# A graph layer whose rounds become one gathered and one dense block, with the count pairs between the products of both slots

## The chip, the cores and the metric

One core of one Trainium2 chip. The metric is the time of one execution in microseconds on the device. The kernel is written for the engines directly: PE (TensorE, matmuls), ScalarE (ACT), VectorE (DVE), GpSimd (POOL) and SyncE (SP) each run a program of their own, and semaphores order them.

## What is computed

x holds 6250 nodes of 256 values, src and dst are 106250 edges sorted by dst, there are L = 2 layers and K = 4 branches.

```python
row, col = (edge_index[0], edge_index[1])
z = x                                      # here relu(layernorm(x))
for l in range(L):
    logits = z @ envW[l] + envb[l]
    weights = jax.nn.softmax(logits / TAU, axis=-1)
    agg = _scatter_mean(z[col], row, N)
    combined = jnp.concatenate([agg, z], axis=-1)
    outputs = jnp.einsum('nd,kdo->nko', combined, W[l]) + z[:, None, :]
    z = jnp.einsum('nk,nko->no', weights, outputs)
    z = jax.nn.relu(z)
```

The kernel returns x plus the last z. The random part is agg: for each node, the mean of z over its in-edges, some 17 of them.

## The kernel before

**Blocks and slots.** The nodes form 49 blocks of 128. For one block and layer PE makes the logits (L1316), eight products with W of 512 columns (`product`, L1328; four with the turned z, four with the turned mean) and, ahead of that, the sum over the in-edges of the block. Work is pipelined by one: in the slot of a block PE makes this block's products and, between them, the sums of the next block. A slot begins with logits, ends with products 6 and 7, and has in it two turns through PE: of the mean (L1237) and of the next z (`turn_z`, L1231, which waits for VectorE's z_in).

**Two ways of summing.** For a *gathered* block, POOL fetches 128 rows of z per tile by an indirect DMA (L720) into a ring of 12 units of two tiles, a unit being free again once PE has used it; PE multiplies each tile by a one-hot matrix that VectorE compares (L871) and adds into PSUM (L1257, L1262). A block has about nine units. For a *dense* block, a table of counts (128 sources x 128 destinations for each of the 49 blocks, one byte each) takes the place of the edges: ScalarE turns four blocks of counts at a time into floats, into one of two halves of `stage` (`fill_stage`, L1057, 13 per block), and PE multiplies them by z, which lies in SBUF whole (`zp`; `group_sum`, L1295 and L1297). A fill waits until PE has left its half of `stage`, PE waits for the fill.

**Building the tables.** A dense block's table is made in layer 0 from 13 pairs of windows of edges: VectorE compares the windows with counters (`window_keys`, L911 and L914), PE multiplies the two comparisons (`window_pair`, L1308), and ScalarE moves the result to bytes in `counts_sb` (`move_pair`, L1069). Pairs come in group 0 (seven) and group 1 (six). There is one buffer of keys, in two halves: the next group may be written when ScalarE has seen the last pair of the group before (s_keyfree). ScalarE stores the finished table to DRAM in layer 0 (L1081), and loads it in layer 1 (L1088, 25 blocks of it and then 24).

**Rounds.** With PER_ROUND = 2 and DENSE_AT = 1 a round has three slots, 16 rounds a layer: the *first slot* (products of a gathered block, sums of the next gathered one; in layer 0 also the six pairs of group 1, behind turn_z), the *dense slot* (sums of a dense block, and eight units of the round's next gathered block between its groups), and the *rest slot* (products of the dense block, the last unit, and the seven pairs of group 0 for the next round, behind turn_z). That makes 33 gathered and 16 dense blocks. Between the layers the results, split into a high and a low part, are read back into zp in seven groups. The order on each engine is the order in which the code is written; the slots are `sparse_slot` and `dense_slot` on PE and the loops over k on VectorE and ScalarE.

Of the kernel before, what the change touches and what calls it, by code (L numbers as in the profile page):

```python
# [23 lines left out]
PER_ROUND = 2  # L24
DENSE_AT = 1
WIN = 5
PAIRS_IN = (7, 6)
FIRST_GROUPS = 4
# [10 lines left out]
def gnn_kernel(nc, x, src, dst, W, envW, envb, out):  # L39
# [12 lines left out]
    assert SPARSE + DENSE == NB and L == 2 and TAIL < P and DENSE_AT == PER_ROUND - 1  # L52
# [18 lines left out]
    assert WPB % 2 == 0 and sum(PAIRS_IN) == WPAIRS and len(PAIRS_IN) == PER_ROUND and 2 * KEYS <= 512  # L71
    assert WINS <= HALF and E >= P
# [6 lines left out]
    assert 1 <= DENSE_AT < PER_ROUND  # L79
# [23 lines left out]
    with ctx:  # L103
# [13 lines left out]
        lo_w = sb("lo_w", [P, WINS], F16)  # L117
# [122 lines left out]
        with edge_ctx:  # L240
# [20 lines left out]
            win_base = parts[:, 0:WINS]  # L261
# [11 lines left out]
            turn_row = turn_ps[0:1, :, :, :].rearrange("o a c n -> o (a c n)")[:, 0:WINS]  # L273
# [7 lines left out]
            compared = ed("compared", [PR, CH, 2, WINS])  # L281
# [49 lines left out]
            with nc.Block() as block:  # L331
# [41 lines left out]
                def _(pool):  # L373
# [15 lines left out]
                    nc.gpsimd.memset(ones_col[:], 1.0).then_inc(s_const, 1)  # L389
                    nc.gpsimd.memset(ones_row, 1.0).then_inc(s_const, 1)  # L390
# [3 lines left out]
                    count_up(win_base, KEYS, WINS, SPARSE * WPB * KEYS).then_inc(s_const, 1)  # L394
# [186 lines left out]
                def _(pe):  # L581
# [20 lines left out]
                    for c in range(WC):  # L602
                        for i in range(CH):
                            for h in range(2):
                                pe.matmul(win_ps[0][0:WP, c:c + 1], compared[:, i, h, of_block(c)],
                                          ones_col[0:PR, :], start=(i == 0 and h == 0), stop=(i == CH - 1 and h == 1))
# [8 lines left out]
                    pe.wait_ge(s_first, 1)  # L615
                    for c in range(WC):
                        pe.matmul(turn_row[:, of_block(c)], first_f[:, c:c + 1], ident[0:WP, 0:WP], start=True, stop=True)
                    for i in range(2):
                        pe.wait_ge(s_winf, i + 1)
                        for c in range(WC):  # L620
                            mm = pe.transpose(win_ps[i][:, of_block(c)], win_f[i][:, c, :], ident[0:WP, 0:WP])
# [22 lines left out]
        with main_ctx:  # L644
# [4 lines left out]
            win_key = mb("win_key", [P, 2 * max(PAIRS_IN), KEYS], BF16)  # L649
# [41 lines left out]
            GROUP_AT = {(DENSE_AT + 1 + g) % ORDER: g for g in range(PER_ROUND)}  # L691
            AHEAD = [g for g in range(PER_ROUND) if DENSE_AT + 1 + g < ORDER]
# [3 lines left out]
            def build_at(k):  # L696
                return GROUP_AT[k] if k in GROUP_AT else None

            PAIR_FROM = [sum(PAIRS_IN[:g]) for g in range(PER_ROUND + 1)]
# [794 lines left out]
```

## Time and profile before

| what | value |
|---|---|
| median of 3 runs | 2441.84 us (2421.46 to 2447.53) |
| the profiled run, own time | 2433.21 us |
| its span | 2431.4 us |
| PE / VectorE / ScalarE busy, share of the span | 74% / 37% / 24% |
| POOL busy | 49% |
| mean granted clock of TensorE | 0.897 |
| gathers (1152 indirect DMAs) | 1151.7 us of POOL |

The span is shown from the first instruction. Busy times are sums over instructions; an engine's idle time stands with the instruction that ends it, and with what released it. "PEq", "ACTq" and "DVEq" are an engine's own sequencer, which is where a semaphore wait shows when the profile finds no later releaser. Busy time by stretch has one row per stretch of the span: its length, each engine's busy us with the number of its instructions (PE, its weight loads, VectorE, ScalarE, POOL), the granted clock of TensorE as a share of 2.4 GHz, the DMA engines' busy share and GB/s.

### The profile page before, as it was taken

The page shows a single profiled execution, that of the slowest core. Times are in us where ns is not written, and L with a number is a line of the kernel's source. Part 1 is how long each engine was busy: PE and PEld are TensorE (multiplying, and loading weights), DVE is VectorE, ACT ScalarE, POOL GpSimd, SP SyncE. Part 2 cuts the span into 40 slices and gives each one's busy share as a digit, 9 for nine tenths or more (in the row PEclk, how much of TensorE's full clock was granted, in tenths as well). Part 3 has the DMA queues.
Part 4 walks back from the last instruction along what each step waited for, and adds up shares of the span by engine and source line. Part 5 has one row for each costly group of instructions (what it writes and reads, how often), then busy time and mean ns, then how long its engine had stood idle before and what let it go on. Part 6 is the DMA issues. An engine that isn't in the chain of part 4 may idle for free. (4 is left out here: it accounts for less than half of the span.)

```text
span 2431.4 us, 35831 instructions
## 1 busy us (share of the span) xinstructions
PE 1796.7 (74%) x8534; PEld 1234.7 (51%) x8535; DVE 888.2 (37%) x2017; ACT 575.5 (24%) x1254; POOL 1196.9 (49%) x1193
## 2 busy tenths in 40 slices
PE   2158787777777768777787278888878888877888
PEld 2135554545555445555454155555555555555555
DVE  6644334444343444343443022332332333332232
ACT  3212322232323222322222011111111111111111
POOL 4654454554454454455442655555545455545443
PEclk9998888999898999998888588998899898988889
DMA  6754454554454454555446855555555555555553
GB/s 219 259 150 129 142 168 126 151 151 130 139 164 148 127 148 139 150 160 151 126 135 205 322 155 161 166 166 172 169 150 164 160 175 171 171 163 169 156 150 113
DMA packets 160202, 393.34 MB, mean 162 GB/s; under 512 B 36989, under 2 KB 61080, under 8 KB 160180
## 3 DMA queue, kind: packets, MB, share of 16 engines
q0 software_dynamic: 92544, 302.70, 43.2%
q10 hardware_dynamic: 33000, 59.36, 6.8%
q1 hardware_dynamic: 34636, 31.01, 4.1%
q8 instruction: 11, 0.18, 0.0%
q14 instruction: 11, 0.09, 0.0%
HBM read 347.61 MB, written 45.37 MB: 162 GB/s over the span
## 5 line engine op out<-in xcount | busy, mean ns | idle before, releaser
L720 POOL DMA_INDIRECT ring<-zp_dram,gather_idx x1152 | 1151.7, 1000 | 1159.2 <-PE agg_ps L1262 492.5
L1295 PE MATMUL agg_ps<-zp,stage 128*128 128x258 f32 x1568 | 508.2, 353 | 216.9 <-PEq L101 143.1
L1295 PEld LDWEIGHTS agg_ps<-zp,stage 128*128 128x128 f32 x1568 | 342.8, 219 | 317.3 <-issue 315.7
L1257 PE MATMUL agg_ps<-ring,onehot 128*128 x1248 | 424.5, 366 | 98.1 <-PEq L101 57.9
L1328 PE MATMUL mix_ps<-w_sb,turned_z 128*128 128x512 f32 x784 | 443.1, 671 | 5.9 <-issue 5.1
L1297 PE MATMUL agg_ps<-zp,stage 128*128 128x256 f32 x1568 | 438.8, 308 | 0.0
L1328 PE MATMUL mix_ps<-w_sb,turned_m 128*128 128x512 f32 x784 | 416.8, 637 | 1.1 <-PEq L101 0.2
L1057 ACT ACTIVATE stage<-counts_sb 128x512 fp32r<-128x512 uint8 (+1 forms) x416 | 244.7, 603 | 680.5 <-ACTq L101 646.4
L1297 PEld LDWEIGHTS agg_ps<-zp,stage 128*128 128x128 f32 x1568 | 342.0, 218 | 34.8 <-issue 34.7
L1262 PE MATMUL agg_ps<-ring,onehot 128*128 x1248 | 343.6, 299 | 19.4 <-issue 19.0
L1257 PEld LDWEIGHTS agg_ps<-ring,onehot 128*128 128x128 f32 x1248 | 253.7, 203 | 165.5 <-issue 163.7
L1262 PEld LDWEIGHTS agg_ps<-ring,onehot 128*128 128x128 f32 x1248 | 254.7, 204 | 65.9 <-issue 65.9
L948 DVE SCALAR_TENSOR_TENSOR mix<-mix_ps,wts,mix 128x256 f32<-128x256 f32 x392 | 188.8, 482 | 219.5 <-DVEq L101 175.0
L871 DVE TENSOR_TENSOR onehot<-nodes,dst_t 128x512 fp32r<-128x512 f32 (+1 forms) x396 | 216.1, 599 | 120.9 <-issue 102.4
L1328 PEld LDWEIGHTS mix_ps<-w_sb,turned_z 128*128 128x128 f32 x784 | 141.2, 212 | 60.1 <-issue 59.1
L1328 PEld LDWEIGHTS mix_ps<-w_sb,turned_m 128*128 128x128 f32 x784 | 137.2, 204 | 61.4 <-issue 60.3
L1069 ACT ACTIVATE counts_sb<-win_ps 128x490 uint8<-128x490 f32 x199 | 119.6, 601 | 111.0 <-ACTq L101 106.3
L922 DVE TENSOR_TENSOR z_in<-zp 128x256 f32 (+1 forms) x98 | 41.5, 423 | 274.3 <-issue 143.2
L942 DVE RECIPROCAL rsum<-ex 128x1 f32<-128x1 f32 x98 | 15.8, 161 | 317.6 <-DVEq L101 183.8
L1094 ACT ACTIVATE turned_z<-turn_ps 128x256 f32<-128x256 f32 x98 | 37.3, 380 | 396.5 <-ACTq L101 359.3
L1231 PE MATMUL turn_ps<-ident,z_in 128*128 128x128 f32 x196 | 43.8, 309 | 112.5 <-PEq L101 81.1
L931 DVE TENSOR_SCALAR mean<-agg_ps,rcnt 128x256 f32<-128x256 f32 x98 | 47.4, 484 | 203.2 <-DVEq L101 190.8
(156 smaller groups left out, 1035.6 us busy)
## 6 DMA issues: line engine op xcount, KB each, us to landing
ring<-zp_dram,gather_idx POOLq DMA_INDIRECT x1152
zp_dram<-zp SPq DMA_DIRECT2D x7, 1792.0 KB, 6.6
a_dram<-counts_sb ACTq DMA_DIRECT2D x16, 784.0 KB
zp_dram<-parts ACTq DMA_DIRECT2D x49, 256.0 KB
zp<-zp_dram SPq DMA_DIRECT2D x4, 1792.0 KB, 14.9
counts_sb<-a_dram ACTq DMA_DIRECT2D x17, 400.0 KB
parts<-in_x ACTq DMA_DIRECT2D x48, 128.0 KB
counts_sb<-a_dram ACTq DMA_DIRECT2D x16, 384.0 KB
```

The source lines that it names most:

```text
L720: pool.indirect_dma_start(out=ring[:, k, t, 0:2 * D].bitcast(F32), out_offset=None, in_=zp_dram[l], in_offset=bass.IndirectOffsetOnAxis(ap ...
L871: return nc.vector.tensor_tensor(onehot[:, place:place + units, :, :].rearrange("p u t n -> p (u t) n"), nodes[:].unsqueeze(1).to_broadcas ...
L931: nc.vector.tensor_scalar(mean[:], agg_ps[:, bank, 0:D], rcnt[:, bass.ds(blk, 1)], None, ALU.mult).then_inc(s_mean, 1)
L948: ins = nc.vector.scalar_tensor_tensor(out=mix[:], in0=mix_ps[i][:, k * D:(k + 1) * D], scalar=wts[:, i * (K // 2) + k:i * (K // 2) + k + ...
L1057: nc.scalar.activation(stage[:, g % 2, 0:n, :], counts_sb[:, g * STAGE:g * STAGE + n, :], ACT.Copy).then_inc(s_staged, 1)
L1069: nc.scalar.activation(counts_sb[:, :, at:at + 2 * WIN].rearrange("p c (v n) -> p c v n", n=WIN), two, ACT.Copy).then_inc(s_evac, 1)
L1231: mm = pe.transpose(turn_ps[:, 0, c, :], z_in[:, c * P:(c + 1) * P], ident[:])
L1257: mm = pe.matmul(agg_ps[:, bank, 0:D + 2], onehot[:, place, t, :], rows[:, :, D:2 * D + 2], start=place == 0 and t == 0, stop=True, skip_g ...
L1262: mm = pe.matmul(agg_ps[:, bank, 0:D], onehot[:, place, t, :], rows[:, :, 0:D], start=False, stop=True, skip_group_check=True)
L1295: pe.matmul(agg_ps[:, bank, 0:D + 2], stage[:, g % 2, i, :], zp[:, c, D:2 * D + 2], start=c == 0, stop=True, skip_group_check=True)
L1297: mm = pe.matmul(agg_ps[:, bank, 0:D], stage[:, g % 2, i, :], zp[:, c, 0:D], start=False, stop=True, skip_group_check=True)
L1328: mm = pe.matmul(mix_ps[i][:, :], (turned_z, turned_m)[what][:, c, :], w[:, i * HALF:(i + 1) * HALF], start=what == 0 and c == 0, stop=wha ...
```

## The change

PER_ROUND is 1 and DENSE_AT 0, so a round is a dense slot and a rest slot, and 24 rounds take 25 gathered and 24 dense blocks; the tiles gathered per layer go from 576 to 432. All 13 pairs of the next table are built within two slots: pairs 0 to 3 of group 0 at the end of the dense slot, 4 to 6 between products 0 to 3 of the rest slot, then group 1, two pairs between products 4, 5 and turn_z, four behind. VectorE builds group 0's keys in the dense slot and group 1's in the rest slot. In layer 1 a table is one load of 784 KB, issued in the rest slot and waited for ahead of fills 0 and 1. The setup makes lists of 624 windows (104 x 6), not 416 (104 x 4), compares in BF16, and builds the whole first table before the rounds. ScalarE reads back four groups of zp and SP three (FIRST_GROUPS), and PE waits for each where it is used.

```diff
-PER_ROUND = 2
-DENSE_AT = 1
+PER_ROUND = 1
+DENSE_AT = 0
-FIRST_GROUPS = 4
+FIRST_GROUPS = 3
-        lo_w = sb("lo_w", [P, WINS], F16)
+        lo_w = sb("lo_w", [P, WINS], U8)
-            compared = ed("compared", [PR, CH, 2, WINS])
+            compared = ed("compared", [PR, CH, 2, WINS], BF16)
...
+            SOON = 4
+            BETWEEN = 2
...
                                 take_logits(l)
-                                if build:
-                                    g = GROUP_AT[k]
-                                    of = dn1 if k > DENSE_AT else dn
-                                    window_keys(of, g, 0)
+                                if dense:
+                                    compare_next(sparse_block(dve, r, 1), 0)
+                                elif first:
+                                    window_keys(dn1, 1, 0)
                                 take_weights()
+                                if dense:
+                                    compare_next(sparse_block(dve, r, 1), 1)
                                 if first and k:
                                     split()
-                                if build:
-                                    window_keys(of, g, 1)
+                                if first:
+                                    if dense:
+                                        window_keys(dn1, 0, 0)
+                                    window_keys(dn1, k, 1)
...
-                    def load_counts(dn, i):
-                        a, b = i * SHARE, min((i + 1) * SHARE, NB)
+                    def load_counts(dn):
+                        act.dma_start(counts_sb[:].rearrange("p c n -> p (c n)"),
+                                      a_dram[bass.ds(dn, 1), :, :].rearrange("o p e -> p (o e)")).then_inc(s_ald, 16)
...
                     def group_sum(l, g, bank):
                         take(pe, s_staged)
+                        if l:
+                            last = min((g + 1) * STAGE, NB) - 1
+                            if g == 0 or last // LOAD > (g * STAGE - 1) // LOAD:
+                                pe.wait_ge(s_zload[last // LOAD], 16)
...
+                    def sparse_slot(l, k, head):
                         bank = bank_of(k)
                         build = l == 0
                         logits_of(l)
                         product(0)
+                        if build:
+                            window_pair(SOON)
                         product(1)
+                        if build:
+                            window_pair(SOON + 1)
                         turn_mean()
+                        product(2)
+                        if build:
+                            for j in range(SOON + BETWEEN, PAIRS_IN[0]):
+                                window_pair(j)
+                        product(3)
...
+                        take(pe, s_Tm)
+                        product(4)
+                        if build:
+                            window_pair(0)
+                        product(5)
+                        if build:
+                            window_pair(1)
                         turn_z()
...
                         product(6).then_inc(s_agg, 1)
+                        if build:
+                            window_pair(2)
+                            window_pair(3)
                         product(7)
...
                     def dense_slot(l, r, dn):
...
                         product(6).then_inc(s_agg, 1)
+                        if l == 0:
+                            window_pair(0)
+                            window_pair(1)
                         product(7)
+                        if l == 0:
+                            for j in range(2, SOON):
+                                window_pair(j)
                         return head
```

PE, the rest slot of layer 0 from behind the last unit to the next slot's logits, before. L1231 is the turn of z, L1308 the pairs (two matmuls each), L1328 the products, L1316 the logits.

```order
L1231 MATMUL turn_ps<-ident,z_in 128x128 x2
L1308 MATMUL win_ps<-win_key,win_lo 128x245 x4
L1328 MATMUL mix_ps<-w_sb,turned_m 128x512
L1308 MATMUL win_ps<-win_key,win_lo 128x245 x4
L1328 MATMUL mix_ps<-w_sb,turned_m 128x512
L1308 MATMUL win_ps<-win_key,win_lo 128x245 x6
```

PE, the same place in the changed kernel; L1365 is a product, L1345 a pair, L1264 the turn of z.

```order
L1365 MATMUL mix_ps<-w_sb,turned_m 128x512
L1345 MATMUL win_ps<-win_key,win_lo 128x245 x2
L1365 MATMUL mix_ps<-w_sb,turned_m 128x512
L1345 MATMUL win_ps<-win_key,win_lo 128x245 x2
L1264 MATMUL turn_ps<-ident,z_in 128x128 x2
L1365 MATMUL mix_ps<-w_sb,turned_m 128x512
L1345 MATMUL win_ps<-win_key,win_lo 128x245 x4
L1365 MATMUL mix_ps<-w_sb,turned_m 128x512
L1345 MATMUL win_ps<-win_key,win_lo 128x245 x4
```

Seven pairs stood behind the turn of z; now two stand ahead of it and four behind.

PE, the passage from the dense slot (last products with the turned mean) into the rest slot of layer 0 in the changed kernel; L1353 is the logits, L1270 the turn of the mean. Before, no pair stood here.

```order
L1334 MATMUL agg_ps<-zp,stage 128x256
L1365 MATMUL mix_ps<-w_sb,turned_m 128x512
L1345 MATMUL win_ps<-win_key,win_lo 128x245 x4
L1365 MATMUL mix_ps<-w_sb,turned_m 128x512
L1345 MATMUL win_ps<-win_key,win_lo 128x245 x4
L1353 MATMUL lg_ps<-envw_sb,turned_z 128x4 x2
L1365 MATMUL mix_ps<-w_sb,turned_z 128x512
L1345 MATMUL win_ps<-win_key,win_lo 128x245 x2
L1365 MATMUL mix_ps<-w_sb,turned_z 128x512
L1345 MATMUL win_ps<-win_key,win_lo 128x245 x2
L1270 MATMUL turn_ps<-ident,mean 128x128 x2
```

Pairs 0 to 3 came to the dense slot's end and 4 and 5 between the rest slot's first products.

VectorE, the rest slot of layer 0 in the changed kernel, between the logits and z_in: L936 and L939 are the two comparisons of the keys, L967 and L968 the weights, L994 and L996 the split of z_out.

```order
L936 REGISTER_ALU
L936 TENSOR_TENSOR win_lo<-lo,lo_w 128x512
L939 ISA
L939 TENSOR_TENSOR win_key<-key,key_w 128x4x245
L967 RECIPROCAL rsum<-ex 128x1
L968 TENSOR_SCALAR wts<-ex,rsum 128x5
L994 TENSOR_SCALAR parts<-z_out 128x256
L996 TENSOR_TENSOR parts<-z_out,parts 128x256
L936 REGISTER_ALU
L936 TENSOR_TENSOR win_lo<-lo,lo_w 128x1024
L939 ISA
L939 TENSOR_TENSOR win_key<-key,key_w 128x8x245
```

The places are those of before, but the first comparison now waits for pair 6 of the same slot, and the second half has 8 windows, not 10.

## Rows read from the trace of the kernel before

**Rows 1.** Busy time by stretch: length, engines' busy us (instructions), clock, DMA share, GB/s.

```profile
1324.77:1379.50 54.73, 20.10 (x63) 12.65 (x63) 7.87 (x20) 3.11 (x9) 29.31 (x31) 0.59 0.99 364
1379.50:1459.55 80.05, 54.52 (x246) 37.71 (x247) 17.95 (x45) 11.98 (x28) 40.70 (x43) 0.77 0.59 176
```

**Rows 2.** The same, layer 0: sums of 16 first, dense, rest slots; one rest slot.

```profile
sum 295.11, PE 251.23 PEld 152.97 DVE 183.62 ACT 75.30 POOL 172.49; mean PE 15.70 PEld 9.56 DVE 11.48 ACT 4.71 POOL 10.78
sum 600.36, PE 445.67 PEld 358.72 DVE 104.72 ACT 162.79 POOL 325.69; mean PE 27.85 PEld 22.42 DVE 6.55 ACT 10.17 POOL 20.36
sum 273.24, PE 190.87 PEld 94.42 DVE 200.81 ACT 95.62 POOL 64.96; mean PE 11.93 PEld 5.90 DVE 12.55 ACT 5.98 POOL 4.06
720.14:737.39 17.25, 12.62 (x48) 6.46 (x46) 12.65 (x25) 6.01 (x13) 6.15 (x5) 0.90 0.36 105
```

**Rows 3.** Layer 1: sums of 15 first, 15 dense, 16 rest slots; one dense, last rest.

```profile
sum 369.35, PE 254.06 PEld 150.98 DVE 103.77 ACT 32.95 POOL 213.85; mean PE 16.94 PEld 10.07 DVE 6.92 ACT 2.20 POOL 14.26
sum 453.63, PE 400.60 PEld 325.00 DVE 118.56 ACT 124.43 POOL 222.38; mean PE 26.71 PEld 21.67 DVE 7.90 ACT 8.30 POOL 14.82
sum 145.31, PE 141.81 PEld 74.18 DVE 62.85 ACT 24.80 POOL 45.52; mean PE 8.86 PEld 4.64 DVE 3.93 ACT 1.55 POOL 2.84
1548.93:1576.61 27.68, 24.73 (x156) 19.90 (x154) 6.96 (x17) 7.78 (x16) 14.91 (x16) 0.98 0.59 167
2409.65:2418.75 9.10, 8.66 (x30) 4.29 (x28) 3.93 (x12) 1.55 (x5) 0.00 (x0) 1.00 0.23 71
```

**Rows 4.** PE's groups by line: layer 0's rounds, then layer 1's from 1459.6.

```profile
L1295 PE MATMUL agg_ps<-zp,stage 128*128 128x258 f32 x784 | 256.5, 355 | 154.6 <-PEq L101 110.7 <-issue 31.1 <-ACT stage L1057 12.6
...
L1295 PE MATMUL agg_ps<-zp,stage 128*128 128x258 f32 x735 | 235.8, 350 | 52.3 <-issue 28.4 <-PEq L101 22.4 <-ACT stage L1057 1.4
```

**Rows 5.** Timeline of a dense slot of layer 0: start, us, engine, line, work.

```profile
688.08 0.41 PE L1297 MATMUL agg_ps<-zp,stage 128*128 128x256 f32 x1
...
695.40 1.15 ACT L1057 ACTIVATE stage<-counts_sb 128x512 fp32r<-128x512 uint8 x2 [8.28 <-ACTq L101]
...
696.18 0.36 PE L1295 MATMUL agg_ps<-zp,stage 128*128 128x258 f32 x1 [4.14 <-PEq L101]
```

**Rows 6.** POOL's timeline: first and last of 16 gathers; one in layer 1.

```profile
670.98 1.30 POOL L720 DMA_INDIRECT ring<-zp_dram,gather_idx  x1 [11.35 <-PE agg_ps L1262]
...
692.75 0.95 POOL L720 DMA_INDIRECT ring<-zp_dram,gather_idx  x1 [0.30 <-issue]
...
1922.01 0.95 POOL L720 DMA_INDIRECT ring<-zp_dram,gather_idx  x1 [0.30 <-issue]
```

**Rows 7.** Timeline of a rest slot of layer 0, then VectorE's groups of keys.

```profile
720.51 1.96 PE L1328 MATMUL mix_ps<-w_sb,turned_z 128*128 128x512 f32 x4
...
730.00 0.41 PE L1231 MATMUL turn_ps<-ident,z_in 128*128 128x128 f32 x2 [2.92 <-PEq L101]
...
735.90 0.37 PE L1308 MATMUL win_ps<-win_key,win_lo 128*128 128x245 bf16 x2 [0.53 <-PEq L101]
735.91 0.58 ACT L1069 ACTIVATE counts_sb<-win_ps 128x490 uint8<-128x490 f32 x1 [0.27 <-ACTq L101]
...
L914 DVE TENSOR_TENSOR win_key<-key,key_w 128x980 bf16<-128x980 f16 x32 | 37.5, 1172 | 0.0
L914 DVE TENSOR_TENSOR win_key<-key,key_w 128x1960 bf16<-128x1960 f16 x16 | 35.1, 2193 | 0.0
...
L911 DVE TENSOR_TENSOR win_lo<-lo,lo_w 128x1024 bf16<-128x1024 f16 x16 | 19.6, 1225 | 0.3
```

**Rows 8.** The half load of a table in the last rest slot, and DMA landings.

```profile
2413.43 0.37 ACTq L1088 DMA_DIRECT2D counts_sb<-a_dram  x1
...
xs<-in_x SPq DMA_DIRECT2D x4, 896.0 KB, 6.8
```

**Rows 9.** Setup: VectorE's window comparisons, and its wait for the first sums.

```profile
25.35 6.44 DVE L466 TENSOR_SCALAR compared<-win_edge,dst_f 105x416 f32<-105x416 f32 x8
...
L929 DVE TENSOR_SCALAR cnt<-agg_ps 128x1 f32<-128x1 f32 x1 | 0.2, 158 | 14.2 <-DVEq L101 14.2
```

More of the change, by code:

```diff
@@ L620, in _ @@
                         for c in range(WC):
[L621 removed]
+                            mm = pe.transpose(part(lists[i], c), win_f[i][:, c, :], ident[0:WP, 0:WP])
                     mm.then_inc(s_wturn, 1)
@@ new lines, in _ @@
+                            blk = block_of(act, r, dn, 0)
+                            if not first:
+                                fetch_x(blk)
+                            for g in range(2, 4):
+                                fill_stage(g)
+                            copy_mean()
+                            for g in range(4, 6):
+                                fill_stage(g)
+                            exps()
+                            for g in range(6, 8):
+                                fill_stage(g)
@@ new lines, in _ @@
+                            scale_z(l)
+                            for g in range(8, STAGES):
+                                fill_stage(g)
+                            copy_z()
+                            if first:
+                                take(act, s_ast, 16)
+                                for j in range(SOON):
+                                    move_pair(0, j)
+                            begin(l)
+                            if first:
+                                act.sem_inc(s_zkept, 1)
+                            else:
+                                finish(l, blk)
@@ new lines, in _ @@
+                            exps()
+                            scale_z(l)
+                            if first:
+                                finish(l, block_of(act, r, dn, 0))
+                                for j in range(2):
+                                    move_pair(1, j)
+                            copy_z()
+                            if first:
+                                for j in range(2, PAIRS_IN[1]):
+                                    move_pair(1, j)
+                                store_counts(dn1)
+                            else:
+                                take(act, s_ald, 16)
@@ L1211, in _ @@
+                            for g in range(2):
+                                fill_stage(g)
+                            begin(l)
+                            finish(l, blk)
                         blk = sparse_block(act, rounds, 0)
```

250 lines of the change are left out of this document (95 added, 155 removed).

## The prediction

> **What bounds the kernel now.** I read the busy time by stretch first, to see where the time lies: the passage between the layers takes 54.7 us of the span, the first round of layer 1 80.1 [rows 1]. Then the same view slot by slot. A round of layer 0 is a first slot of 18.44 us (295.11 over 16), a dense slot of 37.52 (600.36 over 16) and a rest slot of 17.08 (273.24 over 16), 73.0 together and 1168.7 in all, so the rounds begin at 156.1 [rows 1, 2]. In layer 1, leaving the first round out, these are 24.62 (369.35 over 15), 30.24 (453.63 over 15) and 9.08 (145.31 over 16), 63.9 together; behind the last of them, at 2418.75 of 2431.4, come 12.7 us of end [rows 3]. The reader should see there that PE is busy for most of every slot, and that the dense slot of layer 0 is the one with the most PE time lost: 37.52 us for 27.85 of work [rows 2].
>
> Next the groups of PE's lines, for what that loss is. Ahead of the first matmul of a group of counts (L1295) PE idles 154.6 us in layer 0, 9.66 per dense slot, and 52.3 us in the 15 later rounds of layer 1, 3.49 per slot [rows 4]. PE waits there for ScalarE's fills of the stage. The timeline of one dense slot (683.61 to 720.14) says why the fill is late, and it isn't ScalarE: PE's group 0 ends at 688.49, which frees half of the stage, but ScalarE, idle for 8.28 us, starts the fill only at 695.40, and PE idles 4.14 us [rows 5]. So PE's signal arrives about 7 us late. POOL's own timeline shows what runs at that time: gathers, from 670.98 to 693.70, one each 1.25 us; the first of them had waited 11.35 us for PE to free a place in the ring, so gathers do not limit anything themselves [rows 6]. They begin when the first slot frees its nine units, two gathers each, and the 18 last some 22 us, longer than the first slot of layer 0 (18.44), so they run over into the dense slot. In layer 1 the first slot lasts 24.62, the burst is over by 1922.96 and only shorter groups of gathers follow, ahead of a dense slot that starts at 1928.90 [rows 6]: there the idle time is a third. I read from this that late signals of PE go with long bursts of gathers. It is a correlation; the trace names no cause.
>
> **Part by part.** *Mix of blocks.* Per layer 16 rounds of (gathered, dense, gathered) become 24 rounds of (dense, gathered). Layer 0 and 1 lose their first slots, and get 8 dense and 8 rest slots more. Some 8 x 18 gathers less per layer cost nothing and save nothing directly, since POOL waits for PE already [rows 6].
>
> *Dense slot of layer 0.* Old mean 37.52. No burst of a first slot runs into it any more; the unit frees of the dense slot itself remain. Of 9.66 us of idle time per slot I keep 5.0: layer 1 has 3.49 [rows 4], and in layer 0 the first fills still stand behind moves and the store on ScalarE. That is -4.7. PE is busy 27.85 us of it here and 26.71 in the dense slots of layer 1, for the same instructions [rows 2, 3]; with fewer idle stretches I expect the clock of layer 1 and take that difference, -1.1. Added at its tail are pairs 0 to 3, four times 0.37 us of PE [rows 7], +1.5; the wait of pairs 2 and 3 for the moves of 0 and 1 (0.85 each, 0.58 and the 0.27 ahead of it [rows 7]) lies beside product 7. Sum 33.2. Bounds: 29.4 if the idle time falls to 1.3 a slot, 38.9 if nothing but the pairs changes (37.4 + 1.5). I stay between them, nearer to layer 1's row, as it is the row of a dense slot that no burst reaches. VectorE's keys of group 0 (under 7 us, twice the 3.4 us of the second half below) are hidden: it is busy 104.72 us in 16 dense slots [rows 2], 6.5 in 37.
>
> *Rest slot of layer 0.* Old: logits at 720.14, turn of z at 730.00 (9.9 us), then seven pairs to the next logits at 737.39 (7.4 us) [rows 2, 7]. New: three pairs of group 0 stand between the first products, and pair 6 is the last use of the keys' buffers; only then may VectorE write the keys of group 1. Pair 6 ends at about +4.9: logits 0.4 (720.14 to 720.51), three products of 0.98 (1.96 for two), the turn of the mean 0.4, three pairs of 0.37 [rows 2, 7]. VectorE then needs 0.6 (half of 1.23) + 1.17 for the first half of the keys, 1.23 + 2.19 for the second half [rows 7], and, as I estimate from the size of such steps, 0.5 for the weights, 0.8 to split z_out and 0.6 for z_in until PE can turn it: +12.0. PE's products 3 to 5 and the last unit lie beside that. Behind the turn stand four pairs, not seven, at 0.85 each: 7.4 - 2.6 = 4.8. Sum 16.9; I take 17.0, equal to the old one. Bounds: 16.3 if the weights are taken during the wait for the keys' buffers, 19 if PE's signal of pair 6 is 2 us late, as those in [rows 5] are. This wait is new; queued behind it on VectorE are the weights, so ScalarE's scaling and combine wait too.
>
> So T0, a round of layer 0, is 50.2, and 24 make 1205 where 16 made 1168.7.
>
> *Layer 1.* The dense slot now follows a rest slot, and those run at the full clock (1.00, 2.4 GHz) [rows 3], not a first slot in which PE waits (16.94 us busy of 24.62). One dense slot shows what it takes at 0.98: 27.68, against a mean of 30.24 [rows 3]. I take two thirds of that difference, -1.7. The table now comes as one load of 784 KB, issued on ScalarE's queue 3.8 us into the rest slot, as the half is now (2413.43 against 2409.65 [rows 3, 8]); 896 KB of x took 6.8 us to land [rows 8], so I estimate 6.7 for it: it lands at +10.5, the fill takes 0.6 [rows 5], and PE wants it at +10.6 (9.08, logits 0.5, one product 1.0). That is +0.6. Sum 29.1, bounds 27.4 (the fast row, the load hidden) and 31.5 (no clock gain, the load 1.2 late). The rest slot stays 9.1. T1 is 38.2; 24 make 917. FIRST_GROUPS and the new places of the waits for zp touch only the first round. Old rounds cost 63.9 each, 21.3 per block; new ones 19.1 per block.
>
> *Fixed parts.* Before the rounds the first table now has 13 pairs, not 7: 6 x 0.85 = 5.1, and the keys of both groups 2.4 more, since they must be used between; 7.5. Half as many windows again lengthen comparisons (6.44 us [rows 9], +3.2) and the lists' small steps (I allow +1.3); building the keys of 624 windows lies beside the wait of 14.2 us for the first sums [rows 9]. +12 in all, bounds +6 and +18: 168.1. The passage between the layers keeps 54.7, the end 12.7. The first round of layer 1 cost 80.05 against 63.9, 16.2 more [rows 1, 3], as it waits for the rows of zp; I keep 14 of it, since four groups rather than three are left to ScalarE and PE now waits for each group only where it is used.
>
> **Sum.** 168.1 + 24 x 50.2 + 54.7 + 24 x 38.2 + 14 + 12.7 + 1.8 (the profiled run's 2433.2 us less its span) = 2373. The profiled run is 0.4% under the median of the runs, 2441.8. T0 + T1 is 88.4; it would be even with 2433.2 at 90.9, and each us is worth 24.
>
> **The rivals.** *A. More than that.* If late signals go almost wholly when no burst follows a first slot, the dense slots come to 29.5 and 26.7 (30.24 - 3.49): T0 46.5, T1 35.8, 2226 us. For it: slots without a burst behind them show short idle times. Against: the second stall of a dense slot follows the units that the slot itself frees, and these stay.
>
> *B. Slower.* The late signals may have nothing to do with the first slot's burst: the nine units that each dense slot frees are 18 gathers again, so bursts fill the new dense slot as before. Then the dense slots keep 36.5 (with the pairs, one us less for the clock) and 30.8, T0 53.5, T1 39.9, 2493 us; with nothing gained at all, T0 55.9, 2550. It decides once the dense slot of layer 0 is over 35.7. For it: the correlation is all I have, and the idle time of 16 dense slots varies between slots of like bursts. The Trainium skill, SBUF — State Buffer, section "SBUF: two separate sides", states that the engines' ports and the DMA's are disjoint, so that neither slows the other; by that rule fewer gathers would give PE nothing, and this rival holds; the 8.28 us that ScalarE idled beside gathers speak against reading it so far.
>
> *C. The cover is too short.* In layer 0 VectorE's chain after the keys' wait ends at +14, not +12 (2421 us); or in layer 1 the single load is exposed by 3.6 us, not 0.6 (2445); both, 2493. For it: the load can no longer begin until the rest slot, where before a half was under way earlier.
>
> *D. Nothing gained.* Fewer rounds' first slots and more rounds' rest slots cancel: T0 + T1 at 90 to 92, 2410 to 2460.
>
> **Chances.** The forecast with its own range of 2340 to 2410: 0.42. A 0.12, B 0.20, C 0.20, D 0.06. About 1% is what a measurement of this kernel can tell from no change: 2417 to 2466. Faster: the forecast, A, and 0.04 of C, 0.58. Same: 0.13 of C, D, and 0.02 of B, 0.21. Slower: the rest of B and C, 0.21. The range takes the dense slot of layer 0 to either bound alone, 24 x 3.8 below and 24 x 5.7 above: 2280 to 2510. Out of it stay half of A and some of B.
>
> **What would show it.** Right: the dense slot of layer 0 near 33 with idle ahead of a group's first matmul near 5 us a slot, no gap of 4 us in its first third; the rest slots near 17 and 9; the dense slot of layer 1 near 29 with a clock above 0.9. Wrong: idle still near 9 (B); a wait of z's turn over 6 us in the rest slot, or ScalarE's first fill in layer 1 behind the load by 3 us (C); a start of rounds far from 168.

## The result and the profile after

The changed kernel takes 2482.87 us (median of 10 runs), the kernel before 2435.35 in the same runs: ratio 1.021, 95% interval 1.016 to 1.026. It is slower by 1.6 to 2.6%; 2373, faster, was forecast. 2482.87 lies inside the stated range of 2280 to 2510, but on the other side of no change. The profiled run of after took 2501.0 us, its span is 2499.0. The profiled runs of e2 and e4 below took 2453.7 and 2504.2 us and are slow ones of their kernels (medians 2429.0 and 2465.7), so their slots and waits below are somewhat long, while the ratios leave slow runs out.

Busy time by stretch, after: the sums of 24 dense and 24 rest slots of layer 0, of 24 dense and 24 rest slots of layer 1, then the passage between the layers and the first round of layer 1 (columns as in [rows 1]).

```profile
sum 816.37, PE 654.53 PEld 508.53 DVE 318.69 ACT 269.38 POOL 399.19; mean PE 27.27 PEld 21.19 DVE 13.28 ACT 11.22 POOL 16.63
...
sum 432.51, PE 328.89 PEld 163.77 DVE 233.72 ACT 190.77 POOL 36.20; mean PE 13.70 PEld 6.82 DVE 9.74 ACT 7.95 POOL 1.51
...
sum 783.69, PE 636.91 PEld 512.62 DVE 179.43 ACT 210.64 POOL 309.67; mean PE 26.54 PEld 21.36 DVE 7.48 ACT 8.78 POOL 12.90
...
sum 229.31, PE 213.61 PEld 108.67 DVE 95.99 ACT 39.62 POOL 69.12; mean PE 8.90 PEld 4.53 DVE 4.00 ACT 1.65 POOL 2.88
...
1411.89:1473.63 61.74, 23.78 (x63) 14.28 (x63) 7.87 (x20) 1.97 (x6) 34.41 (x36) 0.58 0.80 291
1473.63:1523.07 49.44, 37.49 (x182) 27.10 (x183) 10.77 (x27) 10.53 (x23) 19.84 (x21) 0.81 0.60 188
```

Against [rows 2, 3] and against the forecast:

| part | forecast | measured | difference to the forecast, us |
|---|---|---|---|
| start of the rounds | 168.1 | 163.0 | -5 |
| layer 0, dense slot | 33.2 | 34.02 (816.37 over 24) | +20 |
| layer 0, rest slot | 17.0 | 18.02 (432.51 over 24) | +24 |
| passage | 54.7 | 61.74 | +7 |
| layer 1, rounds with what the first costs more | 931 | 1013.0 (783.69 + 229.31) | +82 |

That is the 128 us by which the profiled run is over 2373. The largest part is the dense slot of layer 1: 32.32 in the mean of the 23 behind the first round, against 29.1.

Where PE idles, by its groups of lines: layer 0 (L1345 are the pairs, L1264 the turn of z), then layer 1 behind its first round.

```profile
L1332 PE MATMUL agg_ps<-zp,stage 128*128 128x258 f32 x1176 | 359.6, 338 | 75.3 <-PEq L101 66.5 <-ACT stage L1082 7.3 <-issue 1.0
...
L1345 PE MATMUL win_ps<-win_key,win_lo 128*128 128x245 bf16 x624 | 128.3, 313 | 91.6 <-PEq L101 66.0 <-issue 24.6
...
L1264 PE MATMUL turn_ps<-ident,z_in 128*128 128x128 f32 x96 | 20.2, 294 | 78.2 <-PEq L101 78.2
...
L1332 PE MATMUL agg_ps<-zp,stage 128*128 128x258 f32 x1127 | 347.4, 339 | 135.2 <-PEq L101 114.3 <-ACT stage L1082 11.6 <-issue 8.9
```

Ahead of the groups of counts PE waits 3.1 us a slot in layer 0 (9.66 before [rows 4], 5.0 forecast), but 5.9 in layer 1 (135.2 over 23; 3.49 before). And a wait has appeared that the forecast priced at nothing: 91.6 us, 3.8 a round, ahead of the pairs.

Timeline of one dense slot of layer 0 (947.31 to 983.48): ScalarE's store of the last finished table, PE at the slot's end, ScalarE's move of pair 0, VectorE's first step behind product 6, and the first and the last of 16 gathers.

```profile
948.37 0.34 ACTq L1106 DMA_DIRECT2D a_dram<-counts_sb  x1
...
974.94 0.59 PE L1345 MATMUL win_ps<-win_key,win_lo 128*128 128x245 bf16 x4
975.37 1.02 PE L1365 MATMUL mix_ps<-w_sb,turned_m 128*128 128x512 f32 x2
982.24 0.57 PE L1345 MATMUL win_ps<-win_key,win_lo 128*128 128x245 bf16 x2 [5.85 <-PEq L101]
...
981.25 0.58 ACT L1094 ACTIVATE counts_sb<-win_ps 128x490 uint8<-128x490 f32 x1 [8.30 <-ACTq L101]
...
979.88 0.16 DVE L954 TENSOR_SCALAR cnt<-agg_ps 128x1 f32<-128x1 f32 x1 [9.86 <-remote]
...
957.44 0.94 POOL L726 DMA_INDIRECT ring<-zp_dram,gather_idx  x1 [25.43 <-PE agg_ps L1295]
...
978.56 0.94 POOL L726 DMA_INDIRECT ring<-zp_dram,gather_idx  x1 [0.30 <-issue]
```

Pairs 0 and 1 end at 975.5. ScalarE, idle for 8.30 us, moves pair 0 only at 981.25, behind the last gather (979.5), and pair 2 waits for that place: 5.85 us. Before it moves pair 0 ScalarE also waits for the store of the last table, but that was issued at 948.37 and lands some 3 us later (3.3 us in the median), so it had long landed. VectorE is late too: product 6 ended at 975.1, its next step starts at 979.88. It is the late signal of [rows 5], behind gathers that the dense slot's own units have freed.

Timeline of a dense slot of layer 1 (1991.19 to 2023.39): ScalarE's queue at the start of its loop, the two fills that PE waits for, PE's last use of the half that the second fill writes, and PE's two waits.

```profile
1995.58 0.36 ACTq L1159 DMA_DIRECT2D out_x<-z_out  x1
1997.92 0.35 ACTq L1126 DMA_DIRECT2D parts<-in_x  x1
1998.40 1.15 ACT L1082 ACTIVATE stage<-counts_sb 128x512 fp32r<-128x512 uint8 x2 [5.13 <-ACTq L101]
...
2013.12 0.63 ACT L1082 ACTIVATE stage<-counts_sb 128x512 fp32r<-128x512 uint8 x1 [8.07 <-ACTq L101]
...
2006.78 0.28 PE L1334 MATMUL agg_ps<-zp,stage 128*128 128x256 f32 x1
...
1999.17 0.36 PE L1332 MATMUL agg_ps<-zp,stage 128*128 128x258 f32 x1 [2.18 <-PEq L101]
...
2013.90 0.36 PE L1332 MATMUL agg_ps<-zp,stage 128*128 128x258 f32 x1 [4.06 <-PEq L101]
```

The second wait is a late signal again: PE had left the half of the stage at 2007.06, and the fill starts at 2013.12. POOL was held up as well: PE had used the next units by 2008.98, POOL's last gather ended at 2011.71, and the next starts only at 2013.96. The first wait is something else: between the result's store and the fetch of x lie 2.3 us in which ScalarE goes from its loop's end to its start (some 1.2 us of them are reads of the round's plan, L682), and fill 2 stands behind that. Before, the same step lay ahead of the first slot, where no fill waited:

```profile
1908.68 0.36 ACTq L1138 DMA_DIRECT2D out_x<-z_out  x1
1910.97 0.35 ACTq L1105 DMA_DIRECT2D parts<-in_x  x1
```

Busy time of single slots of after: a dense slot of layer 0 with the wait and the rest slot behind it, a rest slot behind a dense slot without it, and the last dense slots of layers 0 and 1, where only 4 gathers run.

```profile
947.31:983.48 36.17, 27.05 (x163) 20.97 (x163) 13.38 (x24) 11.46 (x24) 17.49 (x16) 0.91 0.49 146
...
983.48:1001.66 18.18, 14.46 (x52) 7.53 (x51) 9.78 (x20) 7.71 (x16) 2.76 (x2) 0.81 0.15 43
...
414.07:430.40 16.33, 11.54 (x51) 5.96 (x51) 9.72 (x21) 8.23 (x18) 3.16 (x4) 1.00 0.33 94
...
1363.31:1391.98 28.67, 27.14 (x162) 21.05 (x163) 13.30 (x24) 11.29 (x24) 3.79 (x4) 0.94 0.23 74
2448.34:2474.93 26.59, 24.18 (x155) 19.43 (x154) 7.52 (x19) 8.79 (x18) 3.79 (x4) 1.00 0.17 51
```

So a slot without gathers is 5 to 6 us shorter than the mean, and the rest slot behind a wait runs at a granted clock of 0.81 and takes 1.85 us more than one at 1.00.

### The profile page after: what moved, and what is told of

Same layout as the page of the kernel before. It is cut to its first block and busy times, and to the rows that moved or that the text cites. A ratio compares the mean times of both kernels' runs of the same rounds, so it can differ in the third digit from the quotient of the medians.

```text
span 2499.0 us, 38276 instructions
## 1 busy us (share of the span) xinstructions
PE 1898.5 (76%) x9710; PEld 1335.9 (53%) x9711; DVE 932.2 (37%) x1977; ACT 762.0 (30%) x1585; POOL 944.5 (38%) x911
## 5 line engine op out<-in xcount | busy, mean ns | idle before, releaser
L726 POOL DMA_INDIRECT ring<-zp_dram,gather_idx x864 | 893.3, 1034 | 1468.6 <-PE agg_ps L1295 791.0
L1332 PE MATMUL agg_ps<-zp,stage 128*128 128x258 f32 x2352 | 723.6, 339 | 221.7 <-PEq L101 189.1
L1332 PEld LDWEIGHTS agg_ps<-zp,stage 128*128 128x128 f32 x2352 | 490.0, 208 | 371.5 <-issue 368.7
L1082 ACT ACTIVATE stage<-counts_sb 128x512 fp32r<-128x512 uint8 (+1 forms) x628 | 369.1, 603 | 914.4 <-ACTq L101 856.1
L1334 PE MATMUL agg_ps<-zp,stage 128*128 128x256 f32 x2352 | 630.7, 299 | 0.0
L1334 PEld LDWEIGHTS agg_ps<-zp,stage 128*128 128x128 f32 x2352 | 489.6, 208 | 46.6 <-issue 46.5
L1365 PE MATMUL mix_ps<-w_sb,turned_z 128*128 128x512 f32 x784 | 450.4, 670 | 2.8 <-PEq L101 2.4
L1365 PE MATMUL mix_ps<-w_sb,turned_m 128*128 128x512 f32 x784 | 411.4, 624 | 0.8
L1290 PE MATMUL agg_ps<-ring,onehot 128*128 x944 | 281.7, 326 | 28.5 <-issue 18.9
L1295 PE MATMUL agg_ps<-ring,onehot 128*128 x944 | 253.0, 295 | 4.6 <-issue 4.6
L1345 PEld LDWEIGHTS win_ps<-win_key,win_lo 128*128 128x128 bf16 x650 | 66.5, 111 | 282.4 <-issue 277.9
L1290 PEld LDWEIGHTS agg_ps<-ring,onehot 128*128 128x128 f32 x944 | 188.6, 200 | 49.8 <-issue 48.3
L973 DVE SCALAR_TENSOR_TENSOR mix<-mix_ps,wts,mix 128x256 f32<-128x256 f32 x392 | 188.9, 482 | 65.2 <-DVEq L101 35.4
L1345 PE MATMUL win_ps<-win_key,win_lo 128*128 128x245 bf16 x650 | 133.8, 313 | 100.2 <-PEq L101 71.1
L1295 PEld LDWEIGHTS agg_ps<-ring,onehot 128*128 128x128 f32 x944 | 190.1, 201 | 17.9 <-issue 17.9
L939 DVE TENSOR_TENSOR win_key<-key,key_w 128x980 bf16<-128x980 f16 x100 | 181.6, 1816 | 0.0
L1365 PEld LDWEIGHTS mix_ps<-w_sb,turned_z 128*128 128x128 f32 x784 | 138.6, 214 | 30.1 <-issue 29.1
L1365 PEld LDWEIGHTS mix_ps<-w_sb,turned_m 128*128 128x128 f32 x784 | 131.2, 198 | 43.0 <-issue 41.3
L936 DVE TENSOR_TENSOR win_lo<-lo,lo_w 128x512 bf16<-128x512 f16 x100 | 102.0, 1020 | 108.3 <-DVEq L101 103.8
```

What stands on the lines that cost most here:

```text
L726: pool.indirect_dma_start(out=ring[:, k, t, 0:2 * D].bitcast(F32), out_offset=None, in_=zp_dram[l], in_offset=bass.IndirectOffsetOnAxis(ap ...
L939: nc.vector.tensor_tensor(win_key[:, 2 * a:2 * b, 0:KEYS], key16[:].unsqueeze(1).to_broadcast([P, n, KEYS]), key_w[:, bass.ds(w, n)].unsqu ...
L973: ins = nc.vector.scalar_tensor_tensor(out=mix[:], in0=mix_ps[i][:, k * D:(k + 1) * D], scalar=wts[:, i * (K // 2) + k:i * (K // 2) + k + ...
L1082: nc.scalar.activation(stage[:, g % 2, 0:n, :], counts_sb[:, g * STAGE:g * STAGE + n, :], ACT.Copy).then_inc(s_staged, 1)
L1290: mm = pe.matmul(agg_ps[:, bank, 0:D + 2], onehot[:, place, t, :], rows[:, :, D:2 * D + 2], start=place == 0 and t == 0, stop=True, skip_g ...
L1295: mm = pe.matmul(agg_ps[:, bank, 0:D], onehot[:, place, t, :], rows[:, :, 0:D], start=False, stop=True, skip_group_check=True)
```

## The experiments

Theory G: PE's signals come late while POOL issues gathers back to back. Theory L: ScalarE's way back to its loop's start costs layer 1 some 2 us a round. Ratios are to the kernel before, run on the same chip. Slots are means over 24 of the profiled run, us:

| kernel | ratio (95%) | layer 0 dense, rest | layer 1 dense, rest |
|---|---|---|---|
| after | 1.021 (1.016-1.026) | 34.0, 18.0 | 32.7, 9.6 |
| e1 one unit under way | 1.125 (1.121-1.130) | 35.4, 17.3 | 39.4, 11.1 |
| e2 loop end moved | 0.996 (0.990-1.003) | 33.7, 18.0 | 30.9, 9.6 |
| e4 half the bytes | 1.012 (1.008-1.017) | 33.9, 18.0 | 32.4, 9.3 |
| e5 two units, loop end moved | 0.937 (0.933-0.942) | 28.1, 19.5 | 27.9, 11.5 |
| e8 pairs out of the dense tail | 1.010 (1.006-1.014) | 28.3, 24.3 | 32.6, 9.3 |
| e9 pause, loop end moved | 0.879 (0.873-0.885) | 27.3, 17.4 | 25.5, 9.4 |
| e10 two units | 0.963 (0.956-0.969) | 29.7, 18.1 | 30.8, 9.9 |
| e15 pause | 0.902 (0.897-0.906) | 28.3, 17.2 | 27.3, 9.3 |

**e1 and e3: one unit under way, in the changed kernel and in the one before.**

```diff
                                 ).then_inc(s_gath[l][k], 16)
+                            pool.wait_ge(s_gath[l][k], turn * (16 * UT) + 16 * UT)
```

> The changed kernel, but POOL waits until both gathers of a unit have landed before it issues those of the next. Theory G (PE's signals come late while gathers are issued back to back): the 4 to 6 us waits at +19 in the dense slots of layer 1 and at +29 in those of layer 0 go, the rest slots of layer 0 fall from 18.0 to about 16.4, T0 from 52.0 to 48, T1 from 41.8 to 39: about 2483 - 24 x 6.8 = 2320 us, unless nine units now take longer than a round of layer 1 (41 us), which would show as PE waiting for units. Rival (the lateness has nothing to do with gathers): the same waits, 2483 within 1%.

> The kernel before, with POOL paced as in e1. Theory G: the first and second waits of its dense slots (9.66 us a slot in layer 0, 3.49 in layer 1) go to under 3 and 1, so 16 x 6 + 15 x 2.5 = 130 us less, 2305, unless 18 units take longer than a round of layer 1 (64 us). Rival: no change, 2435.

Both kernels got slower, 1.125 and 1.431: a unit now takes some 6 us (e1's gathers below), and PE waits for units, 401.8 us in e1 and 1163.6 in e3. Both forecasts, 2320 and 2305, missed by this. But the waits in question went: 24.3 us ahead of all pairs, where after has 100.2 in all, and none at about +20 of layer 1's dense slots; those at +6, of the loop's end, stayed. The pace was wrong, the theory held.

```profile
629.45 1.90 POOL L726 DMA_INDIRECT ring<-zp_dram,gather_idx  x1 [3.47 <-POOLq L101]
631.64 0.95 POOL L726 DMA_INDIRECT ring<-zp_dram,gather_idx  x1 [0.30 <-issue]
636.70 0.94 POOL L726 DMA_INDIRECT ring<-zp_dram,gather_idx  x1 [4.11 <-POOLq L101]
...
L1346 PE MATMUL win_ps<-win_key,win_lo 128*128 128x245 bf16 x650 | 130.5, 306 | 24.3 <-PEq L101 21.2 <-issue 1.0 <-ACTq L1104 0.3
```

**e2: the end of ScalarE's loop moved.** The body from the fetch of x to the exponentials is `start_of`, the rest `rest_of`.

```diff
-                        with act.Fori(0, rounds) as r:
+                        start_of(zero, dense_no(act, zero))
+                        with act.Fori(1, rounds) as r:
...
+                            rest_of(was, dn, dn1)
+                            start_of(r, dn1)
...
+                        rest_of(was, dense_no(act, was), dense_no(act, rounds))
```

> The changed kernel, but ScalarE's loop over the rounds ends in the middle of the dense slot (behind the exponentials), not between the rest slot's result and fill 2. Theory L (in layer 1 fill 2 is late by ScalarE's way back to the loop's start, 2.3 us): the idle time at +5.5 of the dense slots of layer 1 falls from 2.3 to under 0.5, about 23 x 1.9 = 44 us less, 2440; the later wait at +19 stays. Rival (fill 2 is late because PE's signal of group 0 is): no change, 2483.

0.996 against 1.021, about 2429 us where after has 2483: theory L, and a little more than its 44 us. The later pair e9 and e15 shows the same between them, 25.5 and 27.3 in the dense slot of layer 1. Store and fetch are now 0.68 us apart, fill 2 starts 5.5 us into the slot, not 7.2, and the dense slot of layer 1 falls from 32.7 to 30.9.

```profile
1924.59 0.36 ACTq L1159 DMA_DIRECT2D out_x<-z_out  x1
1925.27 0.34 ACTq L1126 DMA_DIRECT2D parts<-in_x  x1
1925.74 1.15 ACT L1082 ACTIVATE stage<-counts_sb 128x512 fp32r<-128x512 uint8 x2 [3.02 <-ACTq L101]
```

**e4: half the bytes of each gather.**

```diff
-                                    out=ring[:, k, t, 0:2 * D].bitcast(F32), out_offset=None, in_=zp_dram[l],
+                                    out=ring[:, k, t, 0:D].bitcast(F32), out_offset=None, in_=zp_dram[l].rearrange("n (h d) -> (n h) d", h=2),
```

> The changed kernel, but each gather fetches rows of 1 KB, not 2 KB: as many gathers and rows, half the bytes (the low parts of z are left out of the gathered sums and the rows are others, so the result is another). If PE's signals are late by the bytes in flight, the waits at +19 and +29 shrink, 2400 or less; if by the number of gathers or rows, or by POOL's issuing, the waits and the time stay within 1% of 2483.

What it leaves out: the low parts of z are not gathered and the rows are others, so its result is another. 1.012; the slots are those of after within 0.3 us, and the waits stayed: 211.1 us ahead of groups (221.7 in after), 118.6 ahead of pairs (100.2). Bytes are not what makes the signals late.

**e5, e6, e7, e10: two or three units under way.** POOL waits for the landing of the unit before the last (e6: the one before that). e5 and e6 stand on e2, e7 on the kernel before, e10 on the changed one.

```diff
+                            if k >= 1:
+                                pool.wait_ge(s_gath[l][k - 1], turn * (16 * UT) + 16 * UT)
```

> e2 (ScalarE's loop end moved), and POOL waits for the landing of the unit before the last, so that two units (four gathers) are under way at most, three where its loop turns. In e1 a unit took 6.2 us; two under way should take some 3.3 each, 30 us for nine, under the round of layer 1 (40). Theory G (late signals go with many gathers issued back to back): the waits at +17 and +29 go without PE waiting for units, dense slots 30 and 27, rest slots of layer 0 16.5: 2429 - 24 x (3.5 + 1.5 + 3.5) = 2225 us. If fewer gathers under way are not enough, or the lateness sets in already with four, the time is that of e2, 2429.

> As e5 with three units (six gathers) under way at most. Theory G with a limit that builds up over many gathers: between e5 and e2, 2230 to 2430, which tells how many gathers it takes.

> The kernel before with two units under way at most. Theory G: its dense slots lose 5 to 6 us in layer 0 and 2.5 in layer 1, 2436 - 16 x 8 = 2310 us, if 18 units at some 3.3 us (59 us) fit into a round of layer 1 (64); if they do not, PE waits for units and the time rises. Rival (the lateness has nothing to do with gathers): 2436.

> The changed kernel with two units under way at most, ScalarE's loop end left where it is. The waits by theory G go as in e5, the 2.3 us at +5.5 of layer 1's dense slots stay: ratio to the kernel before 0.937 + 0.022 = 0.96, and against the kernel before with the same pace (e7, 0.950) about 1% slower. If the two effects lie beside each other, it is 0.94.

e5 0.937, e6 1.003 (0.999 to 1.008), e7 0.950 (0.943 to 0.957), e10 0.963. Two units take 6% off e2 and 5% off the kernel before; three change nothing. That says little of three: a gather lands some 3.5 us after its issue (the median in e1), so at one each 1.25 us about three are under way (an estimate), and a limit of six hardly binds. In e5 the dense slots lose 5.6 and 3.0 us, and 99.3 us remain ahead of the groups, of 182.3 in e2; the rest slots take 1.5 and 1.9 us more, and 2334 us is well over the 2225 that was expected. e5 and e10 differ by 0.025, as e2 and after do: the two effects add. The kernel before gains as well, 2370 us where 2310 was expected, but not by its waits ahead of groups: these fall from 154.6 to 119.1 us in layer 0 and rise from 62.2 to 135.0 in layer 1. That its waits have the same cause is not shown here; e12 below speaks for it. At the same pace the changed kernel is 1.3% slower than the one before (0.963, 0.950), as expected.

**e8: pairs 0 to 3 out of the dense slot's end.**

```diff
                         product(6).then_inc(s_agg, 1)
-                        if l == 0:
-                            window_pair(0)
-                            window_pair(1)
                         product(7)
...
                         product(0)
                         if build:
-                            window_pair(SOON)
+                            window_pair(0)
+                            window_pair(1)
```

> The changed kernel with pairs 0 to 3 taken from the end of the dense slot into the rest slot (two behind product 0, two behind product 1, three behind product 2). If the pairs' own order on ScalarE makes the wait at +29 of the dense slots of layer 0 (3.8 us a slot on average), it goes, the dense slots come to 29 and the rest slots to 20.5 (keys' buffers free 2.5 later): T0 49.5, 2483 - 60 = 2423. If it is PE's late signals (theory G), they hold up the next thing in line (the mean, the logits, the pairs in the rest slot) and T0 stays at 52 to 53, 2483 to 2510.

1.010. The dense slot loses 5.7 us, the rest slot gains 6.3. PE now waits in the rest slot, 127.9 us ahead of the pairs where after has 100.2: the wait goes with the signal, not with the place.

**e9, e11, e12, e15: a pause of POOL behind each gather.** e9 on e2, e15 on the changed kernel, e12 on the one before; e11 as e9 with two pauses.

```diff
+                                nc.gpsimd.memset(idle[:], 0).then_inc(s_pause, 1)
+                                take(pool, s_pause)
```

> e2 (ScalarE's loop end moved), and behind each gather POOL clears 64 bytes a partition and waits for that, with no wait for a landing: gathers come every 1.7 us or so, not every 1.25. In e5 and e6 POOL got through some 1.6 us per gather when it waited for landings. Theory G, as a backlog (gathers issued faster than they are carried out pile up, and PE's signals are late while the pile lasts): no pile, the waits at +17 and +29 go, and the ratio to the kernel before is that of e5 (0.937) or less. If only the number under way counts and 1.7 us still lets more than five pile up: the waits stay and the ratio is that of e2, 0.996.

> As e9 with two such pauses, a gather every 2.1 us: 18 take 38 us, near a round of layer 1. Theory G as a backlog: no late signals, but POOL near its limit in layer 1: ratio 0.93 to 0.95, with PE waiting for units now and then. If e9 keeps its waits and this has none, the pace at which they start lies between 1.7 and 2.1 us.

> The kernel before with the pause of e9 (a gather every 1.98 us there). It gathers 1152 tiles, not 864: 1152 x 1.98 = 2281 us of POOL, so gathers become its bound: 2281 + some 130 of setup = 2410, ratio 0.99, with PE waiting for units. That would show that the change's fewer gathers are what lets it be paced. If POOL's pace hides, the waits of 9.66 and 3.49 us a slot go and it is 2436 - 16 x 10 = 2280, ratio 0.935.

> The changed kernel with e9's pause and ScalarE's loop end left where it is: 2.3 us more a round of layer 1 than e9, ratio 0.879 + 0.022 = 0.90. Against e12, the change itself is then about 9% faster once PE's signals come in time.

e9 takes 2145.5 us, 0.879; e15 0.902; e11 0.932 (0.926 to 0.938); e12 1.028 (1.023 to 1.033). First PE's groups in e2 over the whole run (L1343 groups of counts, L1356 pairs), then e9, POOL's timeline and the same groups (L1348, L1361):

```profile
L1343 PE MATMUL agg_ps<-zp,stage 128*128 128x258 f32 x2352 | 729.8, 341 | 182.3 <-PEq L101 142.4 <-ACT stage L1082 39.3
...
L1356 PE MATMUL win_ps<-win_key,win_lo 128*128 128x245 bf16 x650 | 136.5, 320 | 94.5 <-PEq L101 78.1 <-issue 13.4 <-ACTq L1103 1.3
```

```profile
1504.74 0.17 POOL L733 MEMSET idle<- 128x64 uint8 x1
1505.71 0.95 POOL L728 DMA_INDIRECT ring<-zp_dram,gather_idx  x1 [0.81 <-POOLq L101]
1506.67 0.17 POOL L733 MEMSET idle<- 128x64 uint8 x1
1507.74 0.95 POOL L728 DMA_INDIRECT ring<-zp_dram,gather_idx  x1 [0.90 <-POOLq L101]
...
L1348 PE MATMUL agg_ps<-zp,stage 128*128 128x258 f32 x2352 | 696.3, 332 | 33.0 <-PEq L101 28.1 <-issue 2.3 <-ACT stage L1087 1.8
...
L1361 PE MATMUL win_ps<-win_key,win_lo 128*128 128x245 bf16 x650 | 126.7, 297 | 26.8 <-PEq L101 16.2 <-issue 3.4 <-ACTq L1108 2.9
```

At a gather each 2.0 us the waits ahead of groups fall from 182.3 us (e2) to 33.0, those ahead of pairs from 94.5 to 26.8. e15 shows the same on after: 221.7 to 84.3 and 100.2 to 23.5, and of the 84.3 most, 47.5, are the waits at +6 of layer 1, those of ScalarE's loop end. e11, at 2.4 us, is bound by gathers in layer 1: PE waits 153.2 us for units. So is e12: at the same pace as e9 it has 1152 gathers to make, not 864. But its waits ahead of the groups went as well, to 27.0 us where before has 216.9. This speaks for the same cause there, less strongly than e9 does, as PE's waits for units also give the fills time.

```profile
L1299 PE MATMUL agg_ps<-zp,stage 128*128 128x258 f32 x1568 | 464.4, 332 | 27.0 <-PEq L101 24.2 <-ACT stage L1061 2.7
...
L1261 PE MATMUL agg_ps<-ring,onehot 128*128 x1248 | 436.8, 371 | 417.3 <-PEq L101 410.5 <-SPq L775 6.3 <-issue 0.2
```

There the change is worth 12% (0.902 against 1.028), more than I expected of e15, as e12 went past its forecast.

**e13, e14, e16 to e18: a slower pace without a standstill.** e13 (before) and e14 (e2): ten register moves behind each gather. e16 (e2), e17 (before), e18 (e2): one or two clears whose end POOL does not wait for.

```diff
+                                take(pool, s_pause, 2)
+                                for i in range(2):
+                                    nc.gpsimd.memset(idle[:, i, :], 0).then_inc(s_pause, 1)
```

> The kernel before with ten register moves of POOL behind each gather, some 0.4 us, so a gather every 1.65 us: 1900 us of POOL, no bound. Theory G as a backlog: at 1.65 us nothing piles up, and the waits go: ratio about 0.93. If 1.65 is still too fast, it stays near 1.00.

> e2 with the ten register moves in place of e9's pause. Backlog theory: as e9, ratio 0.88 (dense slots 27 and 25.5), or a little less. If the pace is too fast, between 0.88 and 0.996.

> e2, and behind each gather POOL clears twice 32 bytes a partition, and waits only for the clears of the gather before (long done): a gather every 1.6 us instead of 1.25, with no standstill of POOL (the register moves of e14 changed no pace, as the trace showed 1.25 still). Backlog theory with the 1.6 us per gather that POOL got through in e5 and e6: on the edge, most waits go, ratio 0.87 to 0.92. If PE's signals need POOL to stand still for a moment, as in e9, not a slower pace: 0.99 as e2.

> The kernel before with the same pace: 1152 gathers x 1.6 = 1843 us of POOL, 58 us for the 36 of a round, near its round of layer 1 without waits. Backlog theory: ratio 0.93 to 0.96, so that the change, paced, is still ahead by some 5%. If a standstill is needed: 1.00.

> As e16 with one clear, a gather every 1.42 us: too fast for 1.6 us each, so late signals stay in part: ratio between e16 and 0.993 (e14).

0.997, 0.993, 0.997, 0.986 (0.979 to 0.993) and 0.992. None tests what it was meant to: the moves left a gather each 1.25 us (e14), and the clears went into the gap that was there, 1.31 us (e16; 132.9 us of waits ahead of groups, 124.9 ahead of pairs).

```profile
1516.19 0.95 POOL L728 DMA_INDIRECT ring<-zp_dram,gather_idx  x1 [0.31 <-issue]
1517.44 0.94 POOL L728 DMA_INDIRECT ring<-zp_dram,gather_idx  x1 [0.30 <-issue]
...
1520.88 0.95 POOL L728 DMA_INDIRECT ring<-zp_dram,gather_idx  x1 [0.16 <-POOLq L101]
1521.84 0.20 POOL L734 MEMSET idle<- 128x32 uint8 x2
1522.19 0.95 POOL L728 DMA_INDIRECT ring<-zp_dram,gather_idx  x1 [0.15 <-POOLq L101]
```

They bound the pace: at 1.31 us the signals are still late, at 2.0 they hardly are. Whether it is the pace or POOL's standing still that lets them through is open, as all kernels that cured it (e1, e9, e15, e12, and e5 in half) did both.

## Why the prediction was wrong

**The reading of the waits was right, what they hang on was half right.** That PE's signals are late with long runs of gathers was called a correlation; e9 and e15 show that these gathers, issued as fast as they are, are the cause, and e1 and e12 agree. The step that failed is *"No burst of a first slot runs into it any more"*, and with it the -4.7 us of a dense slot. The first slot's burst is gone, and the wait of its kind, early in the dense slot, with it (3.1 us a slot ahead of groups, where I kept 5.0). But the units that the dense slot frees are 16 gathers in a row (not 18, as B says), and these delay signals at its end: with 3.8 us ahead of the pairs, 6.9 us of idle time a slot are left, -2.8 us. In layer 1 they are as before: of the 5.9 us a slot ahead of groups some 3.3 are theirs (3.49 before), the rest is the loop's end. That is rival B's mechanism. That its total, 2493, lies near the profiled run's 2501 is luck: T0 53.5 is too high (measured 52.0) and T1 39.9 too low (41.8), some 35 and 41 us in all. Nor does its 36.5 hold the pairs that it names: 37.52 + 1.5 - 1.1 is 37.9. Rival A fell, but e15, with the signals in time, comes near its sum: T0 45.4, T1 36.6 and 2201 us, for 46.5, 35.8 and 2226.

**The pairs.** *"the wait of pairs 2 and 3 for the moves of 0 and 1 ... lies beside product 7"* took the move to follow the pair at once, and priced the wait at nothing. Where it is late it follows 5 to 6 us later, and the wait is 3.8 us a round in the mean. The dense slot came out near its forecast, 34.0 for 33.2, since one miss covered the other.

**The rest slot** has the wait for z's turn that was forecast (78.2 us over 24, 3.3 a slot), and a slot at the full clock took 16.3. The 18.0 come in part from the clock: behind a dense slot with the late pair it was 0.81, and as low as 0.67. But e9's rest slots, hardly any behind a late pair, still take 17.4 at a mean clock of 0.90; where that comes from is not shown.

**Layer 1** is the largest miss, some 74 of the 128 us: its dense slot took 32.3, not 29.1, by two terms. The -1.7 for the clock did not come: the waits late in the slot stayed, and nearly all the dense slots ran at 0.95 or less. And a part of the change was not priced: with the dense slot first in the round, ScalarE's loop end stands between the block's result and fill 2. It was to be seen before, in the 2.3 us between store and fetch shown above; e2 puts it at 2.5% of the time. It was put at nothing, and is not among the rivals. The single load of the table (+0.6) fits: PE waits at group 0 in 8 of 24 slots, 0.4 to 2.2 us.

**Fixed parts:** the start came 5 us earlier, as the counts' matmuls in BF16 are 48 in 4.3 us, not 64 in 11.3; the passage 7 us longer; the first round of layer 1 cost 49.4, 8 more than the others, where I kept 14. Of C, the turn of z came at about +11.4 us in slots at the full clock and at up to +14.5 where pair 6 ended late, at +5.8 to +7.5 instead of +4.1, and the load was hidden.

**The rule** of the Trainium skill that I set beside B (SBUF — State Buffer, "SBUF: two separate sides": engines' and DMA's ports are disjoint) agrees with e4, where half the bytes left the waits as they were. What I drew from it, that fewer gathers would then give PE nothing, does not hold: e9's slower gathers took 12% off e2 (0.879 for 0.996), by signals, not by data.

## What to carry to other kernels

When a consumer starts late behind a producer that had long ended, look at what else runs until the moment it starts; here slower gathers made the kernel 12% faster (e9 against e2), and one waiting instruction behind each was enough. Before work is moved to the start of a loop's body, price the way from the loop's end to its start on the engine that feeds it. A change that takes away one of two causes of a wait can leave the wait.

## What was not expected of the hardware

PE's signals reached ScalarE, VectorE and POOL up to 7 us late while gathers of 128 rows were issued each 1.25 or 1.31 us, whatever their bytes (1 or 2 KB a row), and came nearly in time at 2.0 us (33.0 us of waits ahead of groups left, of 182.3). With at most two units under way about half of these waits stayed (99.3 us, e5). Whether the pace or POOL's standing still counts is open. POOL's register moves behind a gather cost no time, and two clears of 32 bytes 0.06 us, as both lie in the 0.30 us between gathers; a clear that is waited for cost 0.75.
